# Decoder layer on one core: half of the cross-attention transposes given to VectorE, the opening's loads and setup put in another order

## The chip, the cores and the metric

The kernel runs on one core of a Trainium2 chip. The time is the device time of one execution in microseconds (us). The core's engines run side by side, each in the order of its own instruction stream, and wait for one another by semaphores: TensorE (PE), VectorE (DVE), ScalarE (ACT), GpSimd (POOL) and SyncE (SP), which only issues DMAs here.

## What is computed

```python
q, k, v = silu(x @ Wq), silu(x @ Wk), silu(x @ Wv)      # x [4, 512, 512], 16 heads of 32
scores = einsum("bchd,bshd->bhcs", qb, kb) * D           # chunks of 128, D = exp(ld * (i - j)), i >= j
o = scores @ v + (q @ S) * q_decay                       # S: carried state, decayed from chunk to chunk
gate = (x @ Wg1) @ Wg2
o = rmsnorm_per_head(o * sigmoid(gate)) * w
x = layernorm(x + o @ Wo)                                # "x1" below
query = x @ Wq2.T + bq;  key = ctx @ Wk2.T + bk          # ctx_1024 [4, 512, 256], Wq2 [128, 256]
energy = query @ key.T, both from ctx                    # [4, 512, 512]
x = layernorm(x + x @ softmax(energy).T)                 # "x2" below
x = layernorm(x + ((silu(x @ Wg * s) * (x @ Wu * s)) @ Wd) * s)   # weights rounded to fp8, 512 -> 1536 -> 512
```

In the cross-attention both query and key are made from the context, so x1 enters it only at the product with the attention and at the sum behind it.

## The kernel before

Nearly every product of float32 values is made as three matmuls of a high and a low part: `high` (L603, ACT) rounds an operand to its high part, `low` (L828, DVE) subtracts this from the operand for the low part. An operand that has to stand transposed is turned on PE by the helper `turn` (L703: 128x128 transposes against the identity into one PSUM bank, "bank" in the rows); ACT and DVE read that bank for the high and the low part. Four to a bank, `turn` makes one 128x512 tile.

**Phase one** (to about 340 us) is the linear attention. `first_batch_start` lists the opening: four x tiles turned on PE (L1291), the split weights (`setup` 1 and 2: the first 128 columns of Wq and Wk, `setup` 3: the decay table, Wv and the rest), the decay masks (`masks`, ACT L1195, four heads in a stage), then the projections q, k, v (PE L1305, L1316). The decay of each head reaches ACT in two layouts: `ldb`, the 16 values broadcast to 128 partitions, and `ldp`, one value per head in its partitions of 32. ACT's own DMA queue brings both. Batches follow as `heads` (four groups of four heads: scores L1341, probs DVE L1480, values L1270 and L1275, gate L1368, state) and `outputs_and_values` (output projection, and the v and the first gate factor "g1", L1325, of the next batch). What is called gate on ACT is `gt` (L1242), and it holds one PSUM bank until it is read. SP's `run_loads` issues the loads in the same order of stages. Batches 0 to 2 are a loop on all engines; the last is written out in `last_batch`, with the whole cross-attention of batch 0 (stages "X") put between its steps.

**Phase two** runs the FFN of batch b and, beside it, the cross-attention of batch b+1. Its FFN has 12 inner tiles (16 matmuls of x2 with gate and up weights, L767; ACT `th`, DVE `tu` and `fu`, ACT `fu_hi`, POOL `fu_lo`) and 4 down tiles (L781). Each of these 16 is a slot, and `X_STAGES` says which stages of the cross-attention stand behind each: ctx turned (2 tiles of 128x512, "ct"), qk (L688), en (energies), soft (softmax), x1t (x1 turned, 4 tiles), at (attention turned, 4 tiles), xm (product with the attention, and the layernorm), x2t (x2 turned, 4 tiles). Iterations i = 0, 1, 2 do this, i = 3 has an FFN alone. In the first iteration DVE also scales the down weights (`wdn`, L928, one 128x512 piece in each of the 12 inner slots). POOL computes the reciprocal root of each layernorm (`rstd`, L554), on which DVE waits for the final scaling of `y` (L933). The two PSUM banks 6 and 7 are used in turn by the X stages of iterations; a use is released when DVE or ACT has read it. On SP, `load_ctx` (one DMA of 512 KB to `cn`) and `load_x1` (four of 256 KB to `x1n`) bring the next batch.

## Time and profile before

| | us |
|---|---|
| Median of 3 runs | 670.21 (669.89 to 670.47) |
| Profiled execution | 667.85 |
| Its span | 666.1 |
| PE busy | 628.8 (94%) |
| DVE busy | 423.2 (64%) |
| POOL busy | 339.2 (51%) |
| ACT busy | 212.7 (32%) |

The profiled execution is 1.75 us longer than its span, the stretch from the first instruction to the last. Busy times of engines overlap. PE's granted clock was 0.989 of full speed on the mean; of the forty slices on the page two, from 300 and from 333 us, show lower tenths (7 and 8). A wait is charged to the instruction that came last by the profile.

### The profile page before, as it was taken

What the parts mean: (1) busy time and instruction counts of PE and PEld (TensorE: products, weight loads), DVE (VectorE), ACT (ScalarE), POOL (GpSimd) and SP (SyncE); (2) the same over time, 40 slices, a digit from 0 to 9 for tenths busy, and PEclk for the clock granted to TensorE, in tenths of its full rate; (3) what the DMA queues carried; (4) which work ended last, traced back from release to release, by engine and by line L of the source; (5) the groups of instructions that cost most, each with busy time, mean ns of one, the idle gap of its engine ahead of it and who ended that gap; (6) DMA issues with size and microseconds to landing.
All of it is one profiled execution on the core that took longest, in us unless ns stands there. A gap on an engine that the chain in (4) does not pass through costs nothing.

```text
span 666.1 us, 11933 instructions
## 1 busy us (share of the span) xinstructions
PE 628.8 (94%) x4508; PEld 401.6 (60%) x4508; DVE 423.2 (64%) x752; ACT 212.7 (32%) x426; POOL 339.2 (51%) x339
## 2 busy tenths in 40 slices
PE   3999999999999999867999999999999999999996
PEld 2876677666866686646855565455555555544444
DVE  3648857786678757788767755376545675535334
ACT  5433420343034312343624521145211452113310
POOL 1958765778466955766534232352233432326333
PEclk9999999999999999997989999999999999999999
DMA  6513312321204124410050011110110000001001
GB/s 205 142 50 96 90 39 94 95 94 47 94 25 164 31 72 104 143 65 16 22 185 1 0 33 32 47 47 0 31 32 31 31 0 0 0 16 48 0 1 63
DMA packets 29390, 38.18 MB, mean 57 GB/s; under 512 B 8880, under 2 KB 13232, under 8 KB 29360
## 3 DMA queue, kind: packets, MB, share of 16 engines
q1 hardware_dynamic: 27584, 37.25, 17.7%
q10 hardware_dynamic: 1776, 0.53, 0.3%
q8 instruction: 18, 0.29, 0.2%
q14 instruction: 12, 0.10, 0.1%
HBM read 29.39 MB, written 8.39 MB: 57 GB/s over the span
## 4 chain that ended last, share of the span: by engine, by line
PE 73%; DVE 16%; ACT 4%; issue 3%; DMA 1%; POOL 1%; DVEq 0%; ACTq 0%; POOLq 0%; SPq 0%
PE bank L767 22%; PE bank L781 12%; PE bank L688 9%; PE bank L1305 8%; PE bank L1385 6%; PE bank L1316 5%; PE bank L703 3%; DVE probs L1480 3%; DVE magic L1459 2%; DVE magic L1456 2%; PE bank L1341 1%; DVE ogt L1510 1%; PE bank L1270 1%; DVE og L1506 1%; PE bank L1325 1%
## 5 line engine op out<-in xcount | busy, mean ns | idle before, releaser
L767 PE MATMUL bank<-x2t_hi,wgu 128*128 128x512 f16 x384 | 146.7, 382 | 0.8 <-DVE fu L924 0.8
L767 PE MATMUL bank<-x2t_lo,wgu 128*128 128x512 f16 x384 | 146.6, 382 | 0.0
L582 POOL TENSOR_TENSOR fu_lo<-fu,fu_hi 128x512 f16<-128x512 f32 x48 | 55.8, 1163 | 135.1 <-ACT fu_hi L648 135.0
L781 PE MATMUL bank<-wdn,fu_hi 128*128 128x512 bf16 (+1 forms) x204 | 73.5, 367 | 0.0
L781 PE MATMUL bank<-wdn,fu_lo 128*128 128x512 bf16 (+1 forms) x204 | 73.5, 366 | 0.0
L654 ACT ACTIVATE th<-bank,tanh_scale 128x512 f32<-128x512 f32 x48 | 33.0, 688 | 120.4 <-PE bank L767 120.4
L1141 POOL TENSOR_TENSOR rs<-ss_e,neg_half 128x16 f32<-128x16 f32 x16 | 48.9, 3055 | 34.7 <-DVE ss_e L1517 34.7
L767 PEld LDWEIGHTS bank<-x2t_hi,wgu 128*128 128x128 f16 x384 | 37.7, 98 | 47.5 <-issue 4.6
L767 PEld LDWEIGHTS bank<-x2t_lo,wgu 128*128 128x128 f16 x384 | 37.8, 98 | 42.3 <-issue 1.1
L1118 POOL TENSOR_TENSOR raw<-raw,magic 128x512 f32<-128x512 f32 x36 | 50.4, 1401 | 17.7 <-DVE magic L1459 17.7
L919 DVE SCALAR_TENSOR_TENSOR tu<-th,bank 128x512 f32<-128x512 f32 x48 | 32.9, 686 | 35.6 <-ACT th L654 35.6
L924 DVE SCALAR_TENSOR_TENSOR fu<-bank,fuse_scale,tu 128x512 f32<-128x512 f32 x48 | 36.0, 751 | 15.3 <-PE bank L767 15.0
L1480 DVE TENSOR_TENSOR probs<-bank,decay 128x512 f32<-128x512 f32 x64 | 39.7, 682 | 4.0 <-PE bank L1341 4.0
L962 DVE TENSOR_TENSOR y<-bank,down_b 128x512 f32<-128x512 f32 x15 | 10.4, 692 | 45.1 <-PE bank L781 45.1
L551 POOL TENSOR_TENSOR ve<-mv,eps_tile 128x1 f32<-128x1 f32 x32 | 9.8, 308 | 56.8 <-DVE mv L941 40.9
L648 ACT ACTIVATE fu_hi<-fu 128x512 f16<-128x512 f32 x48 | 29.9, 622 | 13.2 <-DVE fu L924 13.2
L1124 POOL TENSOR_TENSOR wgu<-raw,magic 128x512 f32 (+1 forms) x24 | 31.1, 1297 | 3.8 <-POOL raw L1118 3.3
L781 PEld LDWEIGHTS bank<-wdn,fu_hi 128*128 128x128 f16 x204 | 20.0, 98 | 21.4 <-issue 0.8
L1305 PE MATMUL bank<-xt_hi,wq_hi 128*128 128x512 f32 x64 | 27.2, 425 | 5.6 <-DVE wq_lo L1398 5.6
L781 PEld LDWEIGHTS bank<-wdn,fu_lo 128*128 128x128 f16 x204 | 20.0, 98 | 20.6
L1526 DVE TENSOR_TENSOR ot_lo<-og,ot_hi 128x512 fp32r<-128x512 f32 x16 | 20.3, 1268 | 12.9 <-ACT ot_hi L1248 12.9
L590 POOL TENSOR_TENSOR y<-y,x2k 128x512 f32<-128x512 f32 x15 | 19.0, 1267 | 17.0 <-DVE y L962 17.0
(191 smaller groups left out, 1425.8 us busy)
## 6 DMA issues: line engine op xcount, KB each, us to landing
xy<-in_x_dram SPq DMA_DIRECT2D x32, 256.0 KB, 4.4
x_scratch<-xy SPq DMA_DIRECT2D x16, 256.0 KB, 2.2
...
```

What stands on the lines that cost most here:

```text
L582: nc.gpsimd.tensor_tensor(fu_lo[:, f, :], fu[:, f % 2, :], fu_hi[:, f, :], ALU.subtract).then_inc(flo_done, 1)
L654: nc.scalar.activation(th[:, f % 2, :], bank[f % 2][:], ACT.Tanh, scale=tanh_scale[:, f:f + 1]).then_inc(th_done, 1)
L688: mm = nc.tensor.matmul(out_, a(k), bb(k), start=(k == 0 and q == 0), stop=(k == len(ks) - 1 and q == 2))
L767: mm = nc.tensor.matmul(bank[first_bank + f % 2][:], wgu[:, w, k, f * P:(f + 1) * P], xt[:, k, :], start=(k + q == 0), stop=(k == K - 1 an ...
L781: mm = nc.tensor.matmul(bank[4 + t % 2 + h][:, cols], fa[:, f, t * P:(t + 1) * P], wdn[:, f, cols], start=(f + q == 0), stop=(f == FT - 1 ...
L924: nc.vector.scalar_tensor_tensor(out=fu[:, f % 2, :], in0=bank[2 + f % 2][:], scalar=fuse_scale[:, f:f + 1], in1=tu[:, f % 2, :], op0=ALU. ...
L1118: nc.gpsimd.tensor_tensor(piece, piece, magic[:, r % 2, :], ALU.add).then_inc(raw_added, 1)
L1141: nc.gpsimd.tensor_tensor(rs[:, g, :], ss_e[:, g, :], neg_half[:], ALU.pow).then_inc(rs_ready, 1)
L1305: mm = nc.tensor.matmul(bank[n % 2][:], wt["w" + name][:, k, g * P:(g + 1) * P], xt[:, k, :], start=(k + i == 0), stop=(k == K - 1 and i = ...
L1316: mm = nc.tensor.matmul(bank[n % 2][:], xt[:, k, t * P:(t + 1) * P], wt["wv"][:, k, :], start=(k + i == 0), stop=(k == K - 1 and i == 2))
L1385: mm = nc.tensor.matmul(bank[6 + c % 2][:], ot[:, k, c * P:(c + 1) * P], wt["wo"][:, k, :], start=(k + i == 0), stop=(k == K - 1 and i == 2))
L1480: nc.vector.tensor_tensor(probs[:, :, j, :], bank[SC_BANK[j]][:].rearrange("p (c s) -> p c s", c=C), decay[:, g, j, :].unsqueeze(1).to_bro ...
```

## The change

It has four parts.

1. For batches 1 to 3 the context and x1 come as blocks of 32x32: the DMAs place the blocks of a 128x512 tile where the blocks of its transpose belong, in pieces of 128 bytes, 64 KB in each DMA, 8 DMAs for ctx and 16 for x1 (buffers `cnb`, which is `cn` seen otherwise, and `x1b`). DVE then turns each block in place (`ctx_turn`, `x1_turn`: 2 and 4 STREAM_TRANSPOSEs of 128x512). ACT makes the high part and DVE the low part from SBUF instead of from a bank. The 24 transposes on PE and six uses of a bank per batch are gone (24 uses become 18). `x1n` is still loaded, for the sum. In `X_STAGES` the stages begin a slot or more later. SP issues the loads of batch 1 within `last_batch`: the context behind "en" 2, 3, x1 (both forms) behind "x2t" 2, 3, ahead of which it waits for the last output projection.
2. In the opening `ldp` is no longer loaded but made by four small DVE copies from `ldb`, which is now first in ACT's queue; the inputs x and the splits of Wq and Wk stand ahead of most masks. `nw_p` is loaded last of SP's opening loads. Wv's high and low parts are all made by DVE (four casts, four subtracts) instead of by ACT, DVE and POOL.
3. In `heads` the gate stage stands behind the second of four chunks' values instead of ahead of the fourth, and g1 behind the second v tile instead of the first.
4. In `last_batch` the high part of x1 (ACT) stands ahead of the gated stage, and its low part is a stage of its own behind it; a POOL stage (`prep` 7) stands later.

```diff
@@ -266,9 +269,9 @@
-                        if c == C - 1:
+                        st.append(("values", b, g, c))
+                        if c == 1:
                             st.append(("gate", b, g))
-                        st.append(("values", b, g, c))
...
-                return [("v", nb, 0), ("g1", nb), ("v", nb, 1), ("prep", b, 7),
+                return [("v", nb, 0), ("v", nb, 1), ("g1", nb), ("prep", b, 7),
...
-                return [("setup", 0, 0), ("masks", 0, 0), ("masks", 0, 1), ("x", 0, 0), ("x", 0, 1), ("x", 0, 2),
-                        ("x", 0, 3), ("setup", 0, 1), ("setup", 0, 2), ("masks", 0, 2), ("masks", 0, 3), ("setup", 0, 3),
+                return [("setup", 0, 0), ("setup", 0, 1), ("x", 0, 0), ("x", 0, 1), ("masks", 0, 0), ("setup", 0, 2),
+                        ("x", 0, 2), ("x", 0, 3), ("masks", 0, 1), ("masks", 0, 2), ("masks", 0, 3), ("setup", 0, 3),
...
-                    ("values", b, g, 1), ("X", "soft", 0, 1), ("ot", b, g - 1), ("values", b, g, 2), ("gate", b, g),
-                    ("values", b, g, 3), ("prep", b, 6), ("gated", b, g),
-                    ("X", "x1t", 0, 1), ("norm_factors", b, g), ("X", "en", 2, 3), ("X", "soft", 2, 3),
-                    ("prep", b, 7), ("X", "x1t", 2, 3), ("turned_back", b, g), ("ot", b, g), ("X", "at", 0, 1),
-                    ("X", "at", 2, 3), ("prep", b, 8),
+                    ("values", b, g, 1), ("gate", b, g), ("X", "soft", 0, 1), ("ot", b, g - 1), ("values", b, g, 2),
+                    ("values", b, g, 3), ("X", "x1t", 0, 1), ("prep", b, 6), ("gated", b, g),
+                    ("X", "x1t_lo", 0, 1), ("norm_factors", b, g), ("X", "en", 2, 3), ("X", "soft", 2, 3),
+                    ("X", "x1t", 2, 3), ("X", "x1t_lo", 2, 3), ("prep", b, 7), ("turned_back", b, g), ("ot", b, g),
+                    ("X", "at", 0, 1), ("X", "at", 2, 3), ("prep", b, 8),
...
+                    elif st == ("X", "en", 2, 3):
+                        second_ctx()
+                    elif st == ("X", "x2t", 2, 3):
+                        second_x1()
...
-            X_STAGES = [[("ctx",)], [], [("qk",)], [("en", 0, 1), ("soft", 0, 1)], [("x1t", 0, 1)],
-                        [("en", 2, 3), ("soft", 2, 3)], [("x1t", 2, 3)],
-                        [("at", 0, 1)], [("at", 2, 3)], [("xm", 0)], [("xm", 1)], [("xm", 2), ("xm", 3)],
-                        [("x2t", 0, 1)], [("x2t", 2, 3)], [], []]
+            X_STAGES = [[], [("ctx_turn",)], [("ctx",)], [("qk",)], [("en", 0, 1), ("soft", 0, 1)], [("x1_turn", 0)],
+                        [("en", 2, 3), ("soft", 2, 3), ("x1_turn", 1), ("x1t", 0)],
+                        [("at", 0, 1), ("x1_turn", 2), ("x1t", 1)],
+                        [("at", 2, 3), ("x1_turn", 3), ("x1t", 2), ("x1t", 3)], [("xm", 0)], [("xm", 1)],
+                        [("xm", 2), ("xm", 3)], [("x2t", 0, 1)], [("x2t", 2, 3)], [], []]
...
-                    sp.dma_start(cn[:], ctx_t[b]).then_inc(cn_loaded, 16)
+                    if b == 1:
+                        sp.wait_ge(xp_ps, xp_result(0, CT + KC - 1))
+                    else:
+                        sp.wait_ge(ct_done, KC * (b - 1))
+                    for q in range(J):
+                        for k in range(KC):
+                            sp.dma_start(cnb[q * HD:(q + 1) * HD, k, :].rearrange("s (r e) -> s r e", e=HD),
+                                         ctx_blocks[b, q][:, k]).then_inc(cn_loaded, 16)
+
+                def load_x1_blocks(b):
+                    if b == 1:
+                        sp.wait_ge(wo_ps, 1 + B * C)
+                    else:
+                        sp.wait_ge(x1t_done, K * (b - 1))
+                    for t in range(C):
+                        sp.wait_ge(x1_stored[t], 16 * (b + 2))
+                    for k in range(K):
+                        for q in range(J):
+                            sp.dma_start(x1b[q * HD:(q + 1) * HD, k, :].rearrange("s (r e) -> s r e", e=HD),
+                                         x1_blocks[b, k, q]).then_inc(x1b_loaded[k], 16)
 
                 def load_x1(b):
...
+                    elif st[0] == "ctx" and not first_x(b):
+                        act.wait_ge(xp_ps, turned_free(b))
+                        for k in range(KC):
+                            act.wait_ge(ct_turned, KC * (b - 1) + k + 1)
...
-                        pe.wait_ge(xp_done, xp_read(b, CT + KC - 1))
+                        if first_x(b):
+                            pe.wait_ge(xp_done, xp_read(b, CT + KC - 1))
+                        else:
...
+                            if not first_x(b):
+                                pe.wait_ge(x1t_done, K * b)
...
+                    elif st[0] == "ctx_turn":
+                        dve.wait_ge(cn_loaded, 16 + 16 * J * KC * b)
+                        for k in range(KC):
+                            nc.vector.transpose(cnb[:, k, :], cnb[:, k, :]).then_inc(ct_turned, 1)
+                    elif st[0] == "x1_turn":
+                        k = st[1]
+                        dve.wait_ge(x1b_loaded[k], 16 * J * b)
+                        nc.vector.transpose(x1b[:, k, :], x1b[:, k, :]).then_inc(x1_turned, 1)
+                    elif st[0] == "ctx" and not first_x(b):
+                        for k in range(KC):
+                            dve.wait_ge(xhi_done, xhi(b, CT + k))
+                            nc.vector.tensor_tensor(ct_lo[:, k, :], cnb[:, k, :], f32v(ct_hi[:, k, :]), ALU.subtract
+                                                    ).then_inc(ct_done, 1)
...
+                        dve.wait_ge(x1_loaded[t], 16 * (b + 1))
...
-                    elif part == 3:
-
-                        for k in range(1, K, 2):
-                            pool.wait_ge(wvo_hi_done, k + 1)
-                            nc.gpsimd.tensor_tensor(w_lo["wv"][:, k, :], wv_raw[:, k, :], f32v(w_hi["wv"][:, k, :]),
-                                                    ALU.subtract).then_inc(wlo_done, 1)
...
-                            act.dma_start(ldp[j * HD:(j + 1) * HD, :],
-                                         ld.rearrange("(g j) -> j g", j=J)[j:j + 1, :].to_broadcast([HD, G]),
-                                         allow_slow_non_contiguous=True).then_inc(ldp_loaded, 16)
...
-                        act.wait_ge(wv_loaded, 16)
-                        for k in range(K):
-                            nc.scalar.activation(w_hi["wv"][:, k, :], wv_raw[:, k, :], ACT.Copy).then_inc(wvo_hi_done, 1)
...
+                        dve.wait_ge(ldb_loaded, 16)
+                        for j in range(J):
+                            r = slice(j * HD, (j + 1) * HD)
+                            nc.vector.tensor_copy(ldp[r, :], ldb[r, :].rearrange("p (g j) -> p g j", j=J)[:, :, j]
+                                                  ).then_inc(ldp_ready, 1)
...
-                        for k in range(0, K, 2):
-                            dve.wait_ge(wvo_hi_done, k + 1)
+                        dve.wait_ge(wv_loaded, 16)
+                        for k in range(K):
+                            nc.vector.tensor_copy(w_hi["wv"][:, k, :], wv_raw[:, k, :]).then_inc(wv_hi_done, 1)
+                            dve.wait_ge(wv_hi_done, k + 1)
```

ACT at the very start, before (decay is a mask, xt_hi the high part of a turned x tile; a line's x8 stands for eight like it in a row):

```order
L1164 DMA wdn<-in_L_attn_Wq_dram 128x4x128
L1164 DMA wgu<-in_L_attn_Wk_dram 128x4x128
L1166 DMA ldb<-in_L_attn_log_decay_dram 128x16
L1169 DMA ldp<-in_L_attn_log_decay_dram 32x4x1 x4
L1195 ACT_TABLE_LOAD
L1195 ACTIVATE decay<-osq,ldb 128x128 x8
L1205 ACTIVATE xt_hi<-bank 128x4x128 x4
L1195 ACTIVATE decay<-osq,ldb 128x128 x8
L1175 ACTIVATE kdec_t<-ldb,ramp_p 128x16
L1177 ACTIVATE qdec<-qd,ldp 128x128 x4
L1182 ACTIVATE wv_hi<-probs 128x512 x4
```

and now:

```order
L1240 DMA ldb<-in_L_attn_log_decay_dram 128x16
L1243 DMA wdn<-in_L_attn_Wq_dram 128x4x128
L1243 DMA wgu<-in_L_attn_Wk_dram 128x4x128
L1275 ACT_TABLE_LOAD
L1275 ACTIVATE xt_hi<-bank 128x4x128 x2
L1265 ACTIVATE decay<-osq,ldb 128x128 x4
L1275 ACTIVATE xt_hi<-bank 128x4x128 x2
L1265 ACTIVATE decay<-osq,ldb 128x128 x12
L1248 ACTIVATE kdec_t<-ldb,ramp_p 128x16
L1250 ACTIVATE qdec<-qd,ldp 128x128 x4
```

The four `ldp` loads are gone, four of the first eight masks stand behind two x tiles and the other four behind all of them, and the four `wv_hi` have left ACT.

PE in the middle of a batch of phase one, values and gate of one group of heads (L1270 and L1275 are the values; L1368 the gate; L1351 the state's k turned, which uses the bank that the gate held), before:

```order
L1270 MATMUL bank<-probs,v 32x128 [waits b5_done]
L1270 MATMUL bank<-probs,v 32x128 x3
L1275 MATMUL bank<-qd,state 32x128 x4
L1270 MATMUL bank<-probs,v 32x128 x4
L1275 MATMUL bank<-qd,state 32x128 x4
L1368 MATMUL bank<-g_st,wg_st 128x512 [waits b5_done]
L1270 MATMUL bank<-probs,v 32x128 x4
L1275 MATMUL bank<-qd,state 32x128 x4
L1348 REGISTER_ALU
L1349 REGISTER_ALU [waits qkv_done]
L1351 MATMUL bank<-ident,kf 128x128 [waits b5_done]
```

and now (L1340, L1345 the values, L1438 the gate, L1421 k turned):

```order
L1340 MATMUL bank<-probs,v 32x128 [waits b5_done]
L1340 MATMUL bank<-probs,v 32x128 x3
L1345 MATMUL bank<-qd,state 32x128 x4
L1438 MATMUL bank<-g_st,wg_st 128x512 [waits b5_done]
L1340 MATMUL bank<-probs,v 32x128 x4
L1345 MATMUL bank<-qd,state 32x128 x4
L1340 MATMUL bank<-probs,v 32x128 x4
L1345 MATMUL bank<-qd,state 32x128 x4
L1418 REGISTER_ALU
L1419 REGISTER_ALU [waits qkv_done]
L1421 MATMUL bank<-ident,kf 128x128 [waits b5_done]
```

Two chunks of values (16 matmuls) now lie between the gate and the next user of its bank, where one did.

DVE in phase two, iteration 0, around slots 6 to 8 (`tu`, `fu` and `wdn` belong to an inner tile, `att_lo` to the attention turned), before:

```order
L919 SCALAR_TENSOR_TENSOR tu<-th,bank 128x512 [waits th_done]
L924 SCALAR_TENSOR_TENSOR fu<-bank,fuse_scale,tu 128x512 [waits flo_done,u_ps,tu_done]
L928 TENSOR_SCALAR wdn<-wdn,back 128x512
L828 TENSOR_TENSOR x1t_lo<-bank,x1t_hi 128x4x128 [waits xhi_done] x2
L919 SCALAR_TENSOR_TENSOR tu<-th,bank 128x512 [waits th_done]
L924 SCALAR_TENSOR_TENSOR fu<-bank,fuse_scale,tu 128x512 [waits flo_done,u_ps,tu_done]
L928 TENSOR_SCALAR wdn<-wdn,back 128x512
L828 TENSOR_TENSOR att_lo<-bank,att_hi 128x4x128 [waits xhi_done] x2
L919 SCALAR_TENSOR_TENSOR tu<-th,bank 128x512 [waits th_done]
L924 SCALAR_TENSOR_TENSOR fu<-bank,fuse_scale,tu 128x512 [waits flo_done,u_ps,tu_done]
L928 TENSOR_SCALAR wdn<-wdn,back 128x512
L828 TENSOR_TENSOR att_lo<-bank,att_hi 128x4x128 [waits xhi_done] x2
```

and now:

```order
L939 STREAM_TRANSPOSE x1b<-x1b 128x512 [waits x1b1_loaded]
L948 TENSOR_TENSOR x1t_lo<-x1b,x1t_hi 128x512 [waits xhi_done]
L1002 SCALAR_TENSOR_TENSOR tu<-th,bank 128x512 [waits th_done]
L1007 SCALAR_TENSOR_TENSOR fu<-bank,fuse_scale,tu 128x512 [waits flo_done,u_ps,tu_done]
L1011 TENSOR_SCALAR wdn<-wdn,back 128x512
L892 TENSOR_TENSOR att_lo<-bank,att_hi 128x4x128 [waits xhi_done] x2
L939 STREAM_TRANSPOSE x1b<-x1b 128x512 [waits x1b2_loaded]
L948 TENSOR_TENSOR x1t_lo<-x1b,x1t_hi 128x512 [waits xhi_done]
L1002 SCALAR_TENSOR_TENSOR tu<-th,bank 128x512 [waits th_done]
L1007 SCALAR_TENSOR_TENSOR fu<-bank,fuse_scale,tu 128x512 [waits flo_done,u_ps,tu_done]
L1011 TENSOR_SCALAR wdn<-wdn,back 128x512
L892 TENSOR_TENSOR att_lo<-bank,att_hi 128x4x128 [waits xhi_done] x2
```

The two subtracts from a bank (`x1t_lo<-bank`) of slots 4 and 6 are gone from their places; a turn and a subtract stand in each slot of 6 to 8, two subtracts in slot 8, and the subtracts read `x1b`.

## Rows read from the trace of the kernel before

**Rows 1.** The page: busy time of each engine, share of the span, instructions.
```profile
PE 628.8 (94%) x4508; PEld 401.6 (60%) x4508; DVE 423.2 (64%) x752; ACT 212.7 (32%) x426; POOL 339.2 (51%) x339
```

**Rows 2.** The view of waits, PE: us in total, times, longest.
```profile
PE bank L1305 <- DVE wq_lo L1398: 5.6, 1, 5.6
...
PE bank L1351 <- ACT gt L1242: 4.7, 11, 1.4
...
PE bank L1325 <- ACT kn L1236: 2.6, 3, 0.9
PE bank L703 <- DMA cn<-in_ctx_dram: 1.6, 1, 1.6
...
PE bank L688 <- DVE ct_lo L828: 1.4, 2, 0.7
```

**Rows 3.** The chain of waits at the start: start, us, what.
```profile
8.57 2.44 ACT decay L1195 x8
...
11.53 2.48 DVE xt_lo L1465 x4
...
14.39 0.70 DVE wq_lo L1398
...
15.22 7.71 PE bank L1305 x24
```

**Rows 4.** Timeline of PE, the last x tile of the opening: start, us, what.
```profile
8.50 1.11 PE L1291 MATMUL bank<-ident,xy 128*128 128x128 f32 x4 [0.42 <-DMA xy<-in_x_dram]
```

**Rows 5.** A stretch of the opening: us; PE, PEld, DVE, ACT, POOL; clock; DMA share, GB/s.
```profile
8.00:11.00 3.00, 1.20 (x5) 0.71 (x4) 0.00 (x0) 2.99 (x10) 0.00 (x0) 1.00 0.04 0
```

**Rows 6.** Timeline of SP's issues, and the view of DMAs (KB, median us to landing).
```profile
6.25 0.38 SPq L999 DMA_DIRECT2D probs<-in_L_attn_Wv_dram  x1
...
16.77 0.42 SPq L1007 DMA_DIRECT2D raw<-in_L_attn_Wg_dram  x1
...
21.11 0.43 SPq L1010 DMA_DIRECT2D wgu<-in_L_attn_Wo_dram  x1
...
raw<-in_L_attn_Wg_dram SPq DMA_DIRECT2D x8, 64.0 KB, 3.7
...
probs<-in_L_attn_Wv_dram SPq DMA_DIRECT2D x1, 1024.0 KB, 9.8
```

**Rows 7.** Single lines: shortest/median/longest ns, first and last start, forms.
```profile
L1526 DVE TENSOR_TENSOR ot_lo<-og,ot_hi x16: 684/1370/1682, 57.4 to 308.4; 128x512 fp32r<-128x512 f32 x16
...
L828 DVE TENSOR_TENSOR x1t_lo<-bank,x1t_hi x16: 676/681/693, 300.2 to 545.2; 128x512 fp32r<-128x512 f32 x16
...
L1510 DVE STREAM_TRANSPOSE ogt<-og x16: 711/711/714, 46.6 to 298.3; 128x512 f32<-128x512 f32 x16
...
L928 DVE TENSOR_SCALAR wdn<-wdn,back x12: 343/346/1148, 342.7 to 397.5; 128x512 bf16<-128x512 bf16 x12
```

**Rows 8.** The page's groups: an inner tile's two steps on DVE (busy, mean ns; idle before).
```profile
L919 DVE SCALAR_TENSOR_TENSOR tu<-th,bank 128x512 f32<-128x512 f32 x48 | 32.9, 686 | 35.6 <-ACT th L654 35.6
L924 DVE SCALAR_TENSOR_TENSOR fu<-bank,fuse_scale,tu 128x512 f32<-128x512 f32 x48 | 36.0, 751 | 15.3 <-PE bank L767 15.0
```

**Rows 9.** Timeline of PE, phase two: eight transposes, and the inner tile behind them.
```profile
428.13 1.04 PE L703 MATMUL bank<-ident,cn 128*128 128x128 f32 x8
429.00 0.38 PE L767 MATMUL bank<-x2t_hi,wgu 128*128 128x512 f16 x1
```

**Rows 10.** Timeline of PE, iteration 3: the first matmul of an inner tile.
```profile
608.23 0.39 PE L767 MATMUL bank<-x2t_hi,wgu 128*128 128x512 f16 x1 [0.80 <-DVE fu L924]
```

**Rows 11.** Stretches: the whole of iteration 1, and the last batch of phase one.
```profile
424.68:510.79 86.11, 85.42 (x417) 47.52 (x416) 48.98 (x84) 26.47 (x48) 29.61 (x36) 1.00 0.10 31
276.00:338.00 62.00, 51.95 (x459) 39.02 (x458) 50.49 (x103) 28.99 (x59) 36.75 (x42) 0.91 0.14 47
```

**Rows 12.** Timeline of DVE, last batch: the first low part of x1.
```profile
300.16 1.29 DVE L828 TENSOR_TENSOR x1t_lo<-bank,x1t_hi 128x512 fp32r<-128x512 f32 x2 [1.18 <-ACT x1t_hi L603]
```

**Rows 13.** Timeline of PE, batch 0, first group: the user of the gate's bank.
```profile
57.91 0.55 PE L1351 MATMUL bank<-ident,kf 128*128 128x128 f32 x3 [1.44 <-ACT gt L1242]
```

108 lines of the change are left out of this document (69 added, 39 removed).

## The prediction

> **What bounds the kernel now.** First the page's busy times: PE works in 628.8 of 666.1 us, 94%, the next engine, DVE, in 64% [rows 1]. So each part of the change is worth what it takes of PE's work or of PE's 37 idle us. The view of waits names the idle ones: 5.6 us in one piece ahead of the first q matmul, 4.7 in eleven pieces for the gate's ACT step, 2.6 for `kn` ahead of g1, 1.6 for a context load, 1.4 for `ct_lo` [rows 2]. The chain of waits then tells how the 5.6 us come about: masks on ACT from 8.57 for 2.44 us, behind them the high part of the last x tile, four DVE subtracts from 11.53 (2.48), the split of Wq, and q at 15.22 [rows 3]. Last the stretches: in a whole iteration of the loop PE is busy 85.42 of 86.11 us and DVE 48.98, but in the last batch of phase one PE 51.95 of 62.00 and DVE 50.49 [rows 11]. There DVE binds; in the loop there is no wait to win, only matmuls.
>
> **The opening.** Gone are four tiny loads, the eight masks ahead of the high parts of x, and the splits behind all of x. The last x tile is turned at 8.50 + 1.11 = 9.6 [rows 4]. The chain from there is the high part on ACT, 0.5 (11.53 less 8.57 + 2.44), and DVE's two last subtracts at 2.48 / 4 = 0.62 each: 9.6 + 0.5 + 1.2 = 11.3. DVE has ahead of them the ldp copies (128x512 takes 0.68 [rows 7], so four of 32x4 are put at 0.6 together as an estimate), two x subtracts and two splits of about 1.05 each (14.02 to 15.09: a cast, then the subtract of 0.70) [rows 3], 4.0 us in all, which is done by 10.3 if `ldb` and Wq land by 6.3. At worst that delays q to 12. The DMAs moved 0 GB/s from 8 to 11 [rows 5], though Wv was issued at 6.25 and landed only 9.8 later, at 16.05 [rows 6]; the small loads are what stood between, so I take Wv as landing earlier too. Gain 15.22 - 11.3 = 3.9. Ends: Wv lands no earlier, and DVE alone splits it behind that, four casts and four subtracts where the casts ran on ACT: the first v waits up to 2.7, gain 1.2; best 4.6, if x lands earlier as well.
>
> **Gate and g1 in phase one.** Between the gate and the next user of its bank now lie two chunks of values instead of one. The average wait of the ten common ones is (4.7 - 1.4) / 10 = 0.33 [rows 2], and a chunk is 16 matmuls, about as long; so these go. The longest, 1.44, is the first of batch 0 [rows 13], right behind the opening's backlog of DVE, and another lies in the last batch, which DVE binds. I count 2.5 of 4.7. g1 now stands one v tile later, 12 matmuls (an estimate of 2.7 us, from 7.71 us for 24 of them at the opening's slower pace [rows 3]) against a longest wait of 0.9 [rows 2]: all of 2.6 kept. Together 5.1. Ends: 2.5, if the gate's waits only turn up as later ones for DVE, and 6.7.
>
> **Last batch of phase one.** DVE itself waits there 1.18 for ACT's high part of x1 [rows 12]; with `x1t` earlier on ACT and `x1t_lo` later on DVE that goes. Gain 1.2. Ends 0 (ACT is then late with the gated step) and 2 (PE's mean clock there is 0.91 [rows 11], and with fewer pauses may stay up). SP's new wait for the last output projection holds the last two stores of x1 behind it; their readers are loads for later iterations, so I put it at nothing.
>
> **The loop, phase two.** Eight transposes hold PE for 429.00 - 428.13 = 0.87 us [rows 9]; 24 per batch go: 2.6 us in iterations 0, 1 and 2. With them go one `ct_lo` wait of 0.7 in iterations 1 and 2, and the context load's 1.6 in iteration 0 [rows 2]. Against that stand three new lags:
> (a) The transposes were also a pause in which DVE and POOL ended the last inner tile. In iteration 3, which has no X work, PE waited 0.80 for `fu` [rows 10]. Now slots 0 to 2 have none in all iterations: 0.9 in 1 and 2, 0.2 in 0, which has no y of a batch before to finish.
> (b) qk waits for `ct_done`. The subtracts stand behind `tu` and `fu` of slot 2, so they end at `th` (taken as long as `tu`) + 0.69 + 0.75 + 2 x 0.68 = 3.5 to 5.5 us (2 x 1.68) after that tile [rows 7, 8], while PE's next tile takes 428.13 - 424.68 = 3.45 [rows 9, 11]. 0.1 to 2.0; I take 1.2, as DVE is late from (a). In iteration 0 nothing.
> (c) The first xm waits for `x1t_done`. DVE's slots 7 and 8 hold a turn 0.71, a subtract 0.68, two `att_lo` 1.36, `tu` and `fu` 1.44, sum 4.19 [rows 7, 8], in a slot of 3.45 + 0.87 = 4.32 [rows 9], and slot 8 has one subtract more: 0.3 late in iterations 1 and 2. In iteration 0 a `wdn` piece comes on top, 0.35 and up to 1.15 [rows 7], in slots 5 to 8: 2.6 late.
> Iterations 1 and 2: -2.6 - 0.7 + 0.9 + 1.2 + 0.3 = -0.9 each. Iteration 0: -2.6 - 1.6 + 0.2 + 2.6 = -1.4. Sum -3.2. Ends: +3 (all subtracts at their longest) and -6 (the lags find other pauses).
>
> **The sum.** 3.9 + 5.1 + 1.2 + 3.2 = 13.4 off the span, 666.1 to 652.7; the profiled execution from 667.85 to 654.4. The median of the runs shown is 2.4 above the profiled execution, so 656.8.
>
> **A rule weighed.** The subtract with both inputs in SBUF took 684 to 1682 ns, half of them 1370 and more; the one with an input in a PSUM bank took 676 to 693 [rows 7]. The 18 new subtracts are of the first kind, and I take them near the lower end, since POOL is busy in only 29.61 of 86.11 us of an iteration [rows 11]. The Trainium skill ("SBUF — State Buffer", section "SBUF: two separate sides") has VectorE and GpSimd share a port as an exclusive lock that stops the loser. The trace agrees as far as only the form with both inputs in SBUF is spread. What the rule makes of the time is rival A.
>
> **Rivals.** A, the new subtracts take 1.4 to 1.7: both of `ct_lo` lengthen (b), those of `x1t_lo` (c), by 2 us in each of three iterations, 662.8. For it, the median of 1370 [rows 7]. Against it, POOL is less busy in the loop than in phase one, where those were measured (36.75 of 62) [rows 11]. Chance 0.17.
> B, all of phase one is bound by DVE as its last batch is: the gate returns nothing and g1 half, 2.5 + 1.3 less, 660.6. For it, DVE's 50.49 of 62 [rows 11]. Against it, the 37 us of idle PE are few for such a bound. Chance 0.15.
> C, Wv lands as late as before and v waits 2.7: 659.5. For it, 9.8 us for this load [rows 6]. Against it, nothing moved from 8 to 11 [rows 5]. Chance 0.05.
> D, the other side: the block loads are slow. One of 64 KB in pieces of 128 bytes took 3.7 us to landing [rows 6]. If each of 24 per batch keeps the queue that long, 88.8 us, they don't fit an iteration of about 84: batch 1 comes 16 late, the two others some 6 each, 656.8 + 28 = 685. It decides from 3.5 us a load; below 2.7 (16 loads of x1 in the 43 us from the end of phase one to the first xm) it costs nothing. Against it, SP issued three such loads and three others from 16.77 to 21.11, 1.45 us for each of the three [rows 6], which makes 35 per batch, hidden. Chance 0.10. The Trainium skill ("DMA: Bandwidth & Descriptors", section "Specifications") wants pieces of 512 bytes and more for line rate; that speaks for D, and no number here comes from it.
> E, the lags (a) to (c) vanish, since PE's pauses move to where it waits anyway: 5 less, 651.8. Chance 0.13.
> The forecast: 0.40.
>
> **How the numbers follow.** 0.2%, 1.3 us, is what a measurement of this kernel can tell from no change. The forecast, A, B, C and E all end 7 and more below 670.2, and so do most mild forms of D. Faster 0.86, same 0.03, slower 0.11: D, and a little for a mishap that I don't see. The forecast's own range is 651 to 661. A, B, C and E are inside 650.5 to 664.5; D and the tails stay out.
>
> **What would show it.** In the changed kernel: the first q at about 11.3; no wait of PE for `gt` or `kn` above 0.3; in the loop PE waits ahead of inner tile 3 (`fu`), qk (`ct_lo`) and xm (`x1t_lo`) of the sizes (a) to (c), and an iteration 1 of 85.2 for 86.11; the new subtracts at 0.7 (at 1.4: A); the x1 blocks of batch 1 landed before DVE comes to them (else D). I am wrong if a turn on DVE waits for its load with PE behind it, if the first v waits for `wv_lo`, or if the stretch from the first q to 276 shrinks by under 2.

## The result, and the profile of the changed kernel

The changed kernel took 649.97 us in the median of 4 runs (648.88 to 651.26), the kernel before 670.20 (669.89 to 670.47). The ratio is 0.9699, with a 95% interval of 0.9679 to 0.9719. Forecast were 656.8 us and a range from 650.5: the direction was right, the size was not, and the time lies 0.5 below the range. The profiled execution of the changed kernel took 651.26 with a span of 649.5, against 667.85 and 666.1 before. So the two profiled executions are 16.6 us apart, the two medians 20.2; that difference is itself a part of the answer.

The page of the changed kernel, busy times:

```profile
PE 620.2 (95%) x4436; PEld 392.8 (60%) x4436; DVE 436.9 (67%) x780; ACT 211.4 (33%) x422; POOL 332.2 (51%) x337
```

PE has lost 72 records (the transposes of three batches, against [rows 1]) and 8.6 us, and DVE has gained 28 and 13.7 us. The view of waits of PE, in the changed kernel (us in total, times, longest), beside [rows 2]:

```profile
PE bank L746 <- DVE ct_lo L943: 2.9, 2, 1.5
PE bank L831 <- DVE fu L1007: 2.4, 3, 0.8
...
PE bank L1375 <- DVE xt_lo L1542: 1.5, 1, 1.5
PE bank L746 <- DVE ct_lo L892: 1.4, 1, 1.4
...
PE bank L746 <- DVE x1t_lo L948: 1.0, 3, 0.6
```

Gone are the 5.6 ahead of q (1.5 is left), all eleven waits for `gt`, the three for `kn` and the one for the context's load. New in the loop are the three kinds that the prediction had as lags (a), (b) and (c), and new in the last batch of phase one is a wait of 1.4 for `ct_lo` (L892, from a bank), which no step of the prediction had. Four events of PE lay the difference out along the program, in the timelines of PE: the first q, the first scores of batch 0, the third group's scores of batch 3, and the first inner tile. Before, less the q of [rows 3]:

```profile
38.64 0.39 PE L1341 MATMUL bank<-qf,kf 32*128 32x128 f32 x4
...
269.19 0.39 PE L1341 MATMUL bank<-qf,kf 32*128 32x128 f32 x4
...
336.01 0.38 PE L767 MATMUL bank<-x2t_hi,wgu 128*128 128x512 f16 x1
```

And in the changed kernel:

```profile
11.91 0.80 PE L1375 MATMUL bank<-xt_hi,wq_hi 128*128 128x512 f32 x1 [1.53 <-DVE xt_lo L1542]
...
35.98 0.39 PE L1411 MATMUL bank<-qf,kf 32*128 32x128 f32 x4
...
258.54 0.39 PE L1411 MATMUL bank<-qf,kf 32*128 32x128 f32 x4
...
323.75 0.38 PE L831 MATMUL bank<-x2t_hi,wgu 128*128 128x512 f16 x1
...
420.21 0.39 PE L831 MATMUL bank<-x2t_hi,wgu 128*128 128x512 f16 x1 [0.80 <-DVE fu L1007]
```

The stretches of the loop's iterations, PE busy first (iteration 1 of before is in [rows 11]; its iteration 0 was 88.67 long, 336.01 to 424.68, and iteration 2 again 86.11):

```profile
323.75:408.89 85.14, 84.53 (x399) 45.09 (x395) 56.85 (x109) 26.09 (x48) 30.18 (x34) 0.98 0.30 61
408.89:494.58 85.69, 83.22 (x393) 44.60 (x392) 53.37 (x90) 26.52 (x48) 30.05 (x36) 1.00 0.19 43
494.58:580.28 85.70, 83.24 (x393) 44.60 (x392) 53.37 (x90) 26.52 (x48) 30.07 (x36) 1.00 0.03 12
```

| part | forecast | profiled, before to changed |
|---|---|---|
| to the first scores | 3.9 | 2.7 (3.3 at q) |
| gate and g1, to 269 | 5.1 | 8.0 |
| last batch, to the first inner tile | 1.2 | 1.6 |
| iterations 0, 1, 2 | 1.4 + 0.9 + 0.9 | 3.5 + 0.4 + 0.4 |
| sum | 13.4 | 16.6 |
| median over profiled execution | 2.4 before, and carried over | 2.4 before, -1.3 after |

### The profile page after: what moved, and what is told of

Same layout as the page of the kernel before. It is cut to its first block, busy times and chain, and to the rows that moved or that the text cites. A ratio compares the mean times of both kernels' runs of the same rounds, so it can differ in the third digit from the quotient of the medians.

```text
span 649.5 us, 11871 instructions
## 1 busy us (share of the span) xinstructions
PE 620.2 (95%) x4436; PEld 392.8 (60%) x4436; DVE 436.9 (67%) x780; ACT 211.4 (33%) x422; POOL 332.2 (51%) x337
## 4 chain that ended last, share of the span: by engine, by line
PE 87%; DVE 8%; ACT 1%; issue 1%; POOL 1%; DMA 1%; POOLq 0%; DVEq 0%; ACTq 0%
PE bank L831 22%; PE bank L1375 15%; PE bank L845 13%; PE bank L746 10%; PE bank L1386 7%; PE bank L1455 6%; PE bank L1340 3%; PE bank L1411 3%; PE bank L1345 2%; PE bank L761 2%; PE bank L1395 1%; PE bank L1421 1%; PE bank L1361 1%; PE bank L1438 1%; DMA wdn<-in_L_attn_Wq_dram 1%
## 5 line engine op out<-in xcount | busy, mean ns | idle before, releaser
L1045 DVE TENSOR_TENSOR y<-bank,down_b 128x512 f32<-128x512 f32 x15 | 10.4, 692 | 45.1 <-PE bank L845 45.1
L845 PEld LDWEIGHTS bank<-wdn,fu_lo 128*128 128x128 f16 x204 | 20.0, 98 | 20.6
L746 PE MATMUL bank<-att_hi,x1t_hi 128*128 128x512 f32 x64 | 26.8, 418 | 1.3 <-DVE x1t_lo L948 1.0
```

The costliest lines, as they stand in the source:

```text
L746: mm = nc.tensor.matmul(out_, a(k), bb(k), start=(k == 0 and q == 0), stop=(k == len(ks) - 1 and q == 2))
L845: mm = nc.tensor.matmul(bank[4 + t % 2 + h][:, cols], fa[:, f, t * P:(t + 1) * P], wdn[:, f, cols], start=(f + q == 0), stop=(f == FT - 1 ...
```

## The experiments

All are timed in turn with the kernel before on the same chip. In each set of runs that kernel had a median of 667.8 to 668.5, with single runs from 666.9 to 672.3. Gains below are the ratio's, times 668; the interval of one of them is 1.1 to 1.8 us either way.

### The parts one at a time

**gate_alone.**

```diff
-                        if c == C - 1:
-                            st.append(("gate", b, g))
                         st.append(("values", b, g, c))
+                        if c == 1:
+                            st.append(("gate", b, g))
```

(and the same move in `last_batch`). 

> The kernel before with the gate stage moved behind the second chunk's values, nothing else (all batches, the last too). Theory 1 (a wait of PE costs its listed idle time and, on top, the drained end of the last matmul, about 0.1 to 0.2 us each): ten of the eleven waits for gt, 4.1 us, all come back, with 10 x 0.1 on top: 5.0 us less, within 4.4 to 5.6, and no gt wait is left. Theory 2 (the step of the prediction: DVE behind the gate eats about half): 2.5 us less, within 1.5 to 3.2, with new waits of PE for og, probs or g_st.

Measured: ratio 1.0078 (1.0053 to 1.0103), 5.2 us **slower**. Both theories fall. The view of waits of PE in this kernel:

```profile
PE bank L1325 <- ACT kn L1236: 6.5, 3, 2.2
...
PE bank L703 <- DMA cn<-in_ctx_dram: 3.2, 1, 3.2
...
PE bank L688 <- DVE ct_lo L828: 2.8, 3, 1.4
...
PE bank L1361 <- ACT kn L1236: 1.0, 1, 1.0
```

The waits for `gt` did go, 4.7 us. But those for `kn` rose from 2.6 to 7.5, that for the context's load by 1.6 and those for `ct_lo` by 1.4. ACT's timeline in this kernel shows why:

```profile
139.34 0.60 ACT L1242 ACTIVATE gt<-bank 128x512 f32<-128x512 f32 x1 [0.54 <-PE bank L1368]
139.84 0.62 ACT L1248 ACTIVATE ot_hi<-og 128x512 fp32r<-128x512 f32 x1
...
144.86 1.02 ACT L1236 ACTIVATE kn<-bank,kdec_t 128x96 f32<-128x96 f32 x4
```

Before, the same `ot_hi` had run first:

```profile
138.05 0.62 ACT L1248 ACTIVATE ot_hi<-og 128x512 fp32r<-128x512 f32 x1
...
143.38 1.02 ACT L1236 ACTIVATE kn<-bank,kdec_t 128x96 f32<-128x96 f32 x4
```

Now DVE's `ot_lo`, and behind it `og`, the turn, `osq` and at last `kn`, follow 1.5 later, though the `kf` ahead of them on ACT is only 0.6 later (136.80 for 136.16). The listed waits make 3.2 of the 5.2 (4.9 + 1.6 + 1.4 - 4.7), and the profiled execution, 671.24, is 3.4 above that of before. The rest goes with a lower granted clock: the six executions read 0.983 to 0.987, and of the 19 of the kernel before only one read less than 0.988. Why the clock is lower here is open. There is a second chain in phase one that runs through DVE, ACT and POOL from group to group, and PE's waits for `gt` and for `kn` are two places where PE meets it.

**g1_alone.** 

```diff
-                return [("v", nb, 0), ("g1", nb), ("v", nb, 1), ("prep", b, 7),
+                return [("v", nb, 0), ("v", nb, 1), ("g1", nb), ("prep", b, 7),
```

> The kernel before with g1 moved behind the second v tile, nothing else. Theory 1: the three waits for kn, 2.6 us, and 3 x 0.1 to 0.2 on top: 3.0 us less, within 2.7 to 3.3. Theory 2: 2.6 us or less, and what phase one gained beyond the listed waits came from another part.

Measured: 0.9961 (0.9941 to 0.9982), 2.6 less. No wait for `kn` is left. The interval holds both theories.

**gate_and_g1**, the two edits together. 

> The kernel before with gate and g1 both moved, nothing else. In the trace of the gate alone the gt waits were gone and the waits of g1 for kn had grown from 0.9 to 2.2 each, since ot_hi and ot_lo now stand behind gt and push og, osq and kn back by 1. Theory 1 (the two moves are one: g1's later place, 2.7 us further, hides the later kn): no wait for gt and kn, 8.0 less than before, within 6.5 to 8.5, though the two alone gave +6 and -2. Theory 2 (the gate's move costs more than kn shows, and in the changed kernel the opening or the last batch made it good): at most 4 less.

Measured: 0.9899 (0.9878 to 0.9920), 6.7 less, where the two alone give +5.2 and -2.6. Theory 1 holds, at the low end of its range. One wait for `kn` of 1.0 is left, in the first batch, which the changed kernel does not have. The timelines of PE give a batch's length. Before:

```profile
180.19 0.39 PE L1341 MATMUL bank<-qf,kf 32*128 32x128 f32 x4
...
250.47 0.39 PE L1341 MATMUL bank<-qf,kf 32*128 32x128 f32 x4
```

and with gate and g1 moved:

```profile
176.69 0.39 PE L1341 MATMUL bank<-qf,kf 32*128 32x128 f32 x4
...
244.94 0.39 PE L1341 MATMUL bank<-qf,kf 32*128 32x128 f32 x4
```

70.28 to 68.25, so 2.0 a batch. The waits that went are three for `gt`, 0.90 together, and one for `kn`, 0.85: 1.75. The rest, 0.28 or 0.07 a wait, is what a wait costs beyond its listed idle time.

**gate_behind_ot_hi.** To gate_alone:

```diff
-                        if c == 1:
-                            st.append(("gate", b, g))
                         if c == 1 and g >= 1:
                             st.append(("ot", b, g - 1))
+                        if c == 1:
+                            st.append(("gate", b, g))
```

> The kernel gate_alone (gate moved behind the second values, g1 not moved), and on ACT ot_hi stands ahead of gt again in heads, as it does in the kernel before. In the trace of gate_alone ot_hi starts at 139.84 behind gt where it had started at 138.05, ot_lo and og follow 1.5 later, and g1 waits 2.2 for kn where it waited 0.9. Theory 1 (two chains bind phase one: PE, and DVE, ACT and POOL from og over osq, rs and ot to kn; ot_hi behind gt lengthens the second): kn's waits fall back to between 1.2 and 1.8 (0.9 and what PE no longer loses at gt), and the kernel takes 2 to 5 less than gate_alone did, near the kernel before or up to 2 below it. Theory 2 (the position of the gate on PE itself makes kn late): kn still waits 2.2 and the time stays 3 to 6 above the kernel before.

Measured: 1.0029 (1.0012 to 1.0045), 1.9 above before and 3.3 below gate_alone; theory 1 had it at before or up to 2 below. Its waits of PE:

```profile
PE bank L1351 <- ACT gt L1242: 5.0, 7, 1.4
...
PE bank L1325 <- ACT kn L1236: 2.6, 3, 0.9
```

`kn` is back at 0.9, even lower than theory 1 said, so ACT's order did it (of all engines only ACT has both a gate and an `ot` stage). But `gt`, now behind an `ot_hi` that itself waits for DVE, is late again, and the sum of the two is no smaller than before the change. My reading is that the second chain has to be met somewhere, and that g1's later place gives it time, as gate_and_g1 shows for the two moves together.

**opening_alone.** Part 2 of the change alone, its lines of the diff above (order of the opening, no `ldp` loads, `ldb` first, Wv split on DVE):

```diff
-                return [("setup", 0, 0), ("masks", 0, 0), ("masks", 0, 1), ("x", 0, 0), ("x", 0, 1), ("x", 0, 2),
+                return [("setup", 0, 0), ("setup", 0, 1), ("x", 0, 0), ("x", 0, 1), ("masks", 0, 0), ("setup", 0, 2),
...
```

 

> The kernel before with the opening's part of the change, nothing else. In the changed kernel's trace q began 3.3 us earlier and the first scores 2.7 us earlier, with the first x tile landed at 5.17 for 3.95. Theory 1 (that later landing is an accident of one execution): over the runs the gain is 3.9 and more, up to 4.6, and the first x lands near 4 in this trace. Theory 2 (the new order of loads makes x and Wq land later): gain 2.7, within 2.2 to 3.2, and the first x lands after 5 here too.

Measured: 0.9950 (0.9931 to 0.9969), 3.3 less, between the two theories, and the interval, 2.1 to 4.6, holds both. The first x tile landed at 5.26 here too, which is theory 2's sign. The view of waits of PE shows one thing more, beside the 4.7 of [rows 2]:

```profile
PE bank L1337 <- ACT gt L1228: 3.2, 11, 0.6
```

The 1.44 of batch 0 is 0.26 in this kernel. So 1.5 of the waits for `gt` go with the opening alone.

**blocks_alone.** Part 1 alone, with the loads, turns and subtracts of the diff above and the new `X_STAGES`:

```diff
-            X_STAGES = [[("ctx",)], [], [("qk",)], [("en", 0, 1), ("soft", 0, 1)], [("x1t", 0, 1)],
+            X_STAGES = [[], [("ctx_turn",)], [("ctx",)], [("qk",)], [("en", 0, 1), ("soft", 0, 1)], [("x1_turn", 0)],
...
```

 

> The kernel before with the block loads, the turns on DVE, and the stages a slot later; the opening, gate, g1 and the last batch's order as before. Theory 1 (what the changed kernel's trace shows: 3.5 in iteration 0, 0.4 in each of iterations 1 and 2): 4.4 us less, within 3.6 to 5.2. Theory 2 (the loop gives little and part of its gain came from the last batch's new order): under 3. In both the new subtracts on DVE last 0.65 to 0.7 except those of ct_lo beside POOL, over 1.2.

Measured: 0.9920 (0.9900 to 0.9940), 5.3 less, a little above theory 1's range and far from theory 2. Its loop has the three waits for `fu`, the two for `ct_lo` and the three for `x1t_lo` of the changed kernel, in the same sizes. In the changed kernel the groups of the new instructions on DVE (busy, mean ns | idle) are:

```profile
L939 DVE STREAM_TRANSPOSE x1b<-x1b 128x512 f32<-128x512 f32 x12 | 8.4, 702 | 0.0
L948 DVE TENSOR_TENSOR x1t_lo<-x1b,x1t_hi 128x512 fp32r<-128x512 f32 x12 | 7.9, 660 | 0.4
L943 DVE TENSOR_TENSOR ct_lo<-cn,ct_hi 128x512 fp32r<-128x512 f32 x6 | 6.3, 1093 | 0.0
```

The mean of `ct_lo` hides two sizes. Its pairs in iterations 0 and 1, in DVE's timeline:

```profile
337.79 1.28 DVE L943 TENSOR_TENSOR ct_lo<-cn,ct_hi 128x512 fp32r<-128x512 f32 x2
...
422.64 2.52 DVE L943 TENSOR_TENSOR ct_lo<-cn,ct_hi 128x512 fp32r<-128x512 f32 x2
```

and POOL's timeline beside the second pair:

```profile
422.01 1.04 POOL L628 TENSOR_TENSOR x2k<-x2n,one 128x512 f32<-128x512 f32 x1
423.47 1.15 POOL L631 TENSOR_TENSOR fu_lo<-fu,fu_hi 128x512 f16<-128x512 f32 x1 [0.41 <-ACT fu_hi L706]
```

Iteration 2 has 2.52 again. Beside the first pair POOL is idle from 337.72 on.

**last_alone.** Part 4 alone (the later lines of the list move in the same way):

```diff
-                    ("values", b, g, 3), ("prep", b, 6), ("gated", b, g),
-                    ("X", "x1t", 0, 1), ("norm_factors", b, g), ("X", "en", 2, 3), ("X", "soft", 2, 3),
+                    ("values", b, g, 3), ("X", "x1t", 0, 1), ("prep", b, 6), ("gated", b, g),
+                    ("X", "x1t_lo", 0, 1), ("norm_factors", b, g), ("X", "en", 2, 3), ("X", "soft", 2, 3),
```

> The kernel before with part 4 only, the order of x1t, x1t_lo and prep 7 in the last batch. The prediction put 1.2 on it (0 to 2). Theory 1 (that step): 1.2 less, DVE's wait for x1t_hi gone. Theory 2 (in the changed kernel's trace the last batch is only 0.5 to 2 shorter, and PE waits 2.3 for x1t_lo and 2.3 for att there, 3.6 and 1.6 before): what one wait gives the next takes, 0 to 0.5 less.

Measured: 0.9991 (0.9970 to 1.0012), no change that can be told; the interval, from 2.0 less to 0.8 more, holds both theories. The trace speaks for theory 1. DVE's wait for `x1t_hi` is gone, and PE's wait for `x1t_lo` fell from 3.6 to 2.3, while that for `att` rose from 1.6 to 1.8. PE's timeline, before (its first inner tile, at 336.01, is above):

```profile
268.74 0.52 PE L1351 MATMUL bank<-ident,kf 128*128 128x128 f32 x3 [0.33 <-ACT gt L1242]
```

and in last_alone:

```profile
269.17 0.52 PE L1351 MATMUL bank<-ident,kf 128*128 128x128 f32 x3 [0.36 <-ACT gt L1242]
...
334.35 0.38 PE L767 MATMUL bank<-x2t_hi,wgu 128*128 128x512 f16 x1
```

67.27 to 65.18, so 2.1 in this one execution. PE's granted clock from 300 to 312 read 0.72 here and 0.60 before, so a part of the 2.1 may be the clock's.

**no_blocks.** The changed kernel with part 1 undone. 

> The changed kernel with part 1 undone: the loop's context and x1 turned on PE again, the stages in their old slots; opening, gate, g1 and the last batch's order changed. Theory 1 (the parts add up but for the 1.0 that PE waits for kn in the first batch when gate and g1 are moved without the opening): 5.3 above the changed kernel, that is 11.9 to 13.5 below before. Theory 2 (blocks give more beside the other parts than the 5.3 they gave alone): more than 6.5 above the changed kernel.

Measured: 0.9809 (0.9787 to 0.9831), 12.8 below before, and 6.0 above what the changed kernel gave (0.9719, after_again below), in theory 1's range. The blocks are worth 5.3 alone and 6.0 beside the rest. The parts alone, gate and g1 as one, are together 0.0050 + 0.0101 + 0.0080 + 0.0009 = 0.0240, 16.0 us, against 18.8 for the whole. Of the 2.8 between, 1.0 is the `kn` wait of the first batch that the new opening removes. But the 1.5 of `gt` that go with the opening alone stand in two of the parts, so 3.3 are left. I don't explain them; the intervals of the four parts, each 1.3 to 1.4 either way, and that of the whole, 1.8, could hold them.

### The medians

**after_again.** The changed kernel, unchanged. 

> The changed kernel once more, on the same chip and in turn with the kernel before. Theory 1 (the 20 us between the medians hold 2 to 3.5 us of drift between the executions: the kernel before ran at 667.1 to 668.5 in most and 669.8 to 671.6 in some executions): 17 less than before, within 16 to 18.5. Theory 2 (the profiled executions are the odd ones and the medians right): 20 less, within 19 to 21.

Measured: 0.9719 (0.9692 to 0.9746), 18.8 less; the medians, 668.39 and 651.54, differ by 16.9. The ratio's interval, 17.0 to 20.6, holds both theories; the medians lie with the first. (The ratio counts the five of 17 executions of the kernel before that took over 670, the median leaves them out; the means differ by 18.5.) In the set of runs of gate_alone the kernel before ran 19 times: fourteen gave 667.1 to 668.5, five 669.8 to 671.6, and those five are the ones with the lowest granted clock (0.984 to 0.988, the others 0.989 to 0.992). The 670.2 of the runs that the forecast started from lies with the upper group, the profiled 667.85 with the lower. The difference of 2.4 between them is no property of the kernel, and adding it to the forecast was an error. The changed kernel spreads too, 648.52 to 651.65 in five runs, but not by the clock: those two both read 0.992. What sorts its executions is open. The clock falls where phase one ends: in the row PEclk of the page of before, forty slices of 16.7 us, the two lower ones begin at 300 and 333 us. The row of gate_alone has one at 301 that is deeper, none at 333, and two others, at 218 and at the end:

```profile
PEclk9999999999999899996999999999999999999998
```

### What the lags are

**pool_tail_first.** In the changed kernel, POOL alone does `tail` (the two steps of `rstd` for the last tile of a batch) ahead of the next iteration's first inner tile:

```diff
+                        if f == 0 and i > 0 and tail_first:
+                            tail(i - 1)
                         if f < FT:
                             inner_tile(i, f)
                         else:
                             down_tile(i, f - FT)
-                        if f == 0 and i > 0:
+                        if f == 0 and i > 0 and not tail_first:
                             tail(i - 1)
```

> The changed kernel, and on POOL the two steps that make rstd of a batch's last tile stand ahead of the first inner tile of the next iteration instead of behind its fu_lo. In the changed kernel's trace DVE stands 2.9 us for rstd with tu and fu of inner tile 1 behind it, while POOL has mv in hand and waits for fu_hi. Theory 1 (this is what makes the lags a and b): the waits for fu (three of 0.8) go and those for ct_lo (two of 1.46) fall below 0.5; 3 x 0.96 + 2 x 1.1 = 5 less than the changed kernel, within 4 to 6. Theory 2 (the lags come from DVE's own load of the new turns and subtracts): at most the one wait of iteration 3 goes, 1 less.

Measured: 0.9628 (0.9602 to 0.9653); 644.73 against 651.54 for the changed kernel in the same set, 6.8 by the medians and 6.1 by the ratios, a little above theory 1's range. The waits for `fu` and for `ct_lo` in the loop are all gone: 2.4 and 2.9 in five waits, which with 0.16 for each (worked out in the section on the prediction) makes 6.1. In the changed kernel POOL's timeline reads:

```profile
415.55 1.16 POOL L631 TENSOR_TENSOR fu_lo<-fu,fu_hi 128x512 f16<-128x512 f32 x1 [2.47 <-ACT fu_hi L706]
416.67 0.19 POOL L600 TENSOR_TENSOR ve<-mv,eps_tile 128x1 f32<-128x1 f32 x1
416.93 0.55 POOL L603 TENSOR_TENSOR rstd<-ve,neg_half 128x1 f32<-128x1 f32 x1
```

and DVE's:

```profile
417.52 1.25 DVE L1016 TENSOR_SCALAR y<-y,mv,rstd 128x512 f32<-128x512 f32 x1 [2.87 <-POOL rstd L603]
```

POOL waits 2.5 for an `fu_hi` that no one needs soon, with the short `rstd` queued behind it; DVE waits for `rstd` with `tu` and `fu` of the next tile queued behind that. With POOL's two steps first, DVE's line is:

```profile
415.53 0.55 DVE L1018 TENSOR_SCALAR y<-y,mv,rstd 128x512 f32<-128x512 f32 x1 [0.71 <-POOL rstd L605]
```

Two us earlier, and no inner tile of PE waits for DVE in that kernel.

**before_pool_tail.** The same edit on the kernel before. 

> The kernel before, and on POOL only the rstd of a batch's last tile ahead of the next iteration's first inner tile. On the changed kernel this gave 6 to 7. Theory 1 (the transposes covered most of the lag; in this kernel only the 0.80 of iteration 3 and two waits of 0.69 for ct_lo are exposed): those three waits go, with 0.16 for each drained end: 2.7 less, within 2 to 3. Theory 2 (what the move gives does not depend on the transposes): 5 or more less.

Measured: 0.9946 (0.9926 to 0.9966), 3.6 less; theory 1 said 2 to 3, and the interval, 2.3 to 4.9, reaches into it; theory 2's 5 is outside. So the lag was there all along, and the transposes covered a part of it: 3.6 before, 6.1 after (about half by the central values; the intervals are 1.3 and 1.7 either way).

**ldb_behind_wq.** On pool_tail_first, in ACT's queue:

```diff
-                        act.dma_start(ldb[:], ld.rearrange("(a h) -> a h", a=1).to_broadcast([P, H])
-                                      ).then_inc(ldb_loaded, 16)
                         for w, dst, src in (("wq", wq_raw, wq), ("wk", wk_raw, wk)):
                             act.dma_start(dst[:, :, FIRST], src.rearrange("(k p) n -> p k n", p=P)[:, :, FIRST]
                                           ).then_inc(wqk_loaded[w, "first"], 16)
+                        act.dma_start(ldb[:], ld.rearrange("(a h) -> a h", a=1).to_broadcast([P, H])
+                                      ).then_inc(ldb_loaded, 16)
```

and the four `ldp` copies at the head of setup 3. 

> The kernel pool_tail_first, and in the opening ldb is issued behind the first parts of Wq and Wk (as in the kernel before, but with no ldp loads), and the four ldp copies on DVE stand at the head of setup 3. In three executions with the new opening the first x tile landed at 5.1 to 5.3 and Wq at 7.15; in those with the old one x at 3.8 to 4.3. Theory 1 (ldb, 128 pieces to 128 partitions issued first, holds up x and Wq): the first x lands near 4, Wq near 5.2, q starts by 10.9 where it was 11.9, and the kernel is 1 less than pool_tail_first, within 0.5 to 1.8. Theory 2 (x and Wq land late because both now share the DMA engines with nothing ahead to spread them, or by chance of the execution): no change, within 0.4.

Measured: 0.9619 (0.9598 to 0.9640), 643.00 us; by the ratio only 0.6 less than pool_tail_first, by the profiled spans 2.1 (643.3 and 641.2). The time alone doesn't tell the theories apart, the trace does. PE's timeline in this kernel:

```profile
3.87 1.09 PE L1363 MATMUL bank<-ident,xy 128*128 128x128 f32 x4 [3.87 <-DMA xy<-in_x_dram]
...
10.32 0.80 PE L1377 MATMUL bank<-xt_hi,wq_hi 128*128 128x512 f32 x1 [1.43 <-DVE xt_lo L1544]
```

and the changed kernel's first and last x tiles on PE:

```profile
5.17 2.32 PE L1361 MATMUL bank<-ident,xy 128*128 128x128 f32 x8 [5.17 <-DMA xy<-in_x_dram]
...
9.26 1.11 PE L1361 MATMUL bank<-ident,xy 128*128 128x128 f32 x4 [0.24 <-DMA xy<-in_x_dram]
```

and its DVE, the start of Wq's split and the last two subtracts of x:

```profile
7.17 0.43 DVE L1466 CAST wq_hi<-wdn 128x512 fp32r<-128x512 f32 x1 [1.21 <-DMA wdn<-in_L_attn_Wq_dram]
...
10.57 1.28 DVE L1542 TENSOR_TENSOR xt_lo<-bank,xt_hi 128x512 fp32r<-128x512 f32 x2
```

With the 8 KB of `ldb` issued first, x landed at 5.1 to 5.4 in all five kernels that have this order; with it third, at 3.8 to 4.3 in all the others. Wq's split begins at 4.59 for 7.17. Theory 1 holds for the landings, and q is 1.6 earlier than in the changed kernel (the moved `ldp` copies have no part in this: DVE stood idle ahead of Wq's split in both kernels). This is the fastest version of the study, 0.9619 of before and 1.0% below the changed kernel by the two ratios.

## Why the prediction was wrong, step by step

Between the forecast, 656.8, and the measured 649.97 lie 6.8 us. 3.7 of them are the last step of the sum, the carried 2.4 where the median came out 1.3 below the profiled execution. The other 3.1 are the terms, and these missed in both directions: gate and g1 gave 2.9 more than forecast, iteration 0 2.1 more and the last batch 0.4 more; the opening gave 1.2 less and iterations 1 and 2 together 1.0 less. That the profiled execution came out as near as it did, 651.26 for 654.4, is thus in part luck.

- **The opening.** Forecast 3.9, measured 3.3 at q and 2.7 at the first scores. The masks, the splits and the tiny loads went as described. The step that failed is the start of its chain, the last x tile turned at 9.6 and, beside it, DVE free by 10.3 if Wq landed by 6.3: `ldb`, first in the queue, held x and Wq up by over a us. The tile was turned at 9.26 + 1.11 = 10.4, and DVE, at work without a pause from 7.17, came to the last two subtracts at 10.57 and ended them at 11.85; q began at 11.91. A second term was missing: the first q matmuls stand 0.43 us apart and later ones 0.23. Twelve of them were slow in the changed kernel, nine before, though the granted clock in these stretches reads 1.00 in both, and so 0.65 of the 3.3 was given back. Rival C did not come: Wv landed at 14.8, DVE waited 2.9 for it, and PE never.
- **Gate and g1.** Forecast 2.5 + 2.6, measured together 6.7 alone and 8.0 in the changed kernel. The step that failed is the treatment of the two as separate sums. I took half of the gate's waits as lost to DVE, and all of g1's as kept. In fact the gate's move alone costs 5.2 (3.2 in listed waits), and once g1 is out of the way of `kn` both sums are kept whole: 4.1 (ten of eleven waits lie before 269) + 2.6, and some 1.3 that is not in the listed idle times. Of the 4.1, 1.5 go with the opening alone (opening_alone), so the 8.0 is not gate's and g1's by themselves. The chunk of values was mis-sized too: its two steps of eight matmuls start 0.35 apart (210.58 and 210.93 in PE's timeline of before), 0.7 in all and not 0.33, which only makes the waits go more surely. Rival B, DVE binding all of phase one, had a chain through the right engine, but what the traces show of it is where PE comes to `kn`.
- **Last batch.** Forecast 1.2; 1.6 in the changed kernel with all other parts ahead of it. Alone its time tells nothing (0.6 less, interval from 2.0 less to 0.8 more), and one profiled execution gained 2.1. DVE's wait for `x1t_hi` went as forecast. The 1.6 holds a loss that the prediction did not have, the new wait of 1.4 for `ct_lo`; it stands in gate_alone and gate_and_g1 as well, so it comes with the gate's move.
- **The loop, what was removed.** 0.87 for eight transposes fits what iteration 1 gained (next point). Iteration 0 gained 3.5 for 1.4. The step that failed is lag (c), put at 2.6 and measured 0.6: DVE did the turns and subtracts of x1 in 0.70 and 0.66 and caught up between slots. Lag (a), put at 0.2, did not show.
- **The loop, the lags.** (a) 0.9 forecast, 0.80 listed; (b) 1.2 and 1.46; (c) 0.3 and 0.2. The sizes were near, but iterations 1 and 2 gained 0.4 each and not 0.9. The step that failed is the price of a wait, taken at its listed idle time. Ahead of the `fu` wait the last start is at 419.03 and the next at 420.21: 1.18, where tiles without a wait have 0.22 between starts. That is 0.96 lost for 0.80 listed, since the idle time counts from the end of a matmul that has run out alone. With 0.16 on every wait: 2.6 + 0.69 + 0.16 - (0.80 + 1.46 + 0.21 + 3 x 0.16) = 0.5, near the 0.4. And (a) was put down to the missing pause; the pause only covered POOL's order, which pool_tail_first shows as the cause of (a) and (b) both. The size of (a) came out near because it was read from a wait, that of iteration 3 [rows 10], which has the same cause: before_pool_tail removes it.
- **The rule weighed, and rival A.** The twelve subtracts of `x1t_lo` took 0.66. The six of `ct_lo` took 1.09 on the mean: a pair took 1.28 in iteration 0 and 2.52 in iterations 1 and 2, where POOL makes `fu_lo` and `x2k` beside it. In pool_tail_first, where one POOL step overlaps the pair of iteration 1 and not two, that pair took 2.14. Rival A's 6.0 was far too much; the excess is 1.2 in each of two iterations. The Trainium skill ("SBUF — State Buffer", section "SBUF: two separate sides") has VectorE and GpSimd share a port as an exclusive lock, for a VectorE step with two SBUF inputs against a GpSimd step that reads SBUF. The trace agrees as far as the line's spread, 0.68 to 1.64, goes with POOL's work beside it; no run here changes that work alone.
- **Rival D.** SP issued the 16 block loads of x1 from 322.21 to 332.06, 0.6 us each, median landing 2.5, and DVE turned the first at 352.11. Nothing ever waited for a block load.
- **The last step of the sum.** 2.4 us were added because the runs shown stood that much above the profiled execution. after_again shows that this is the spread of single executions and no property of the kernel: there the medians lie 0.5 above the profiled 667.85 of the kernel before and 0.1 below the profiled execution of the changed one. In the kernel before the spread goes with the granted clock, in the changed kernel its cause is open. Without this step the forecast is 654.4, against 651.26 for the profiled execution.
